# A fused tokenizer, attention and spline network: the hand-over between images re-cut, and a new timetable

## The chip, the cores and the metric

The kernel runs on one core of a Trainium2 chip. The figure of merit is the device time of one launch in microseconds, for all 32 images. A core has several engines that run their own instruction streams and meet only through semaphores: PE (TensorE, matrix products into the accumulator banks called PSUM), DVE (VectorE), ACT (ScalarE), POOL (GpSimd), and SP, which here only issues DMA transfers.
## The reference

For each of 32 images, 196 patches are projected to 192 channels and 77 text tokens are appended (273 tokens). Then comes one transformer block in which the feed-forward part is a two-layer spline network (192 to 512 to 192):

```python
h = _L0_tok_ref(x, L0_tok_W, L0_tok_b)                  # patches @ W.T + b
h = jnp.concatenate([h, txt], axis=1)                   # 273 tokens, 192 channels
h = h + _L0_attn_ref(_layernorm(h), ...)                # 12 heads, bias by distance bucket
h = h + _L0_ffn_ref(_layernorm(h), w1, w2)              # kan_layer(kan_layer(z, w1), w2)

def kan_layer(x, w):
    basis = bspline_basis(x)                            # 16 cubic spline values per element
    return jnp.einsum('ndk,odk->no', basis, w)
```

## The kernel before

The work of three images overlaps. One pass of the main loop (`body`, line 634) does the attention of image i, the spline network of image i-1, the residual addition of image i-2, and the tokenizer, the first normalization and the q, k, v projections of image i+1. The loop makes 29 passes; three passes before it and three behind it are written out with fewer parts.

A pass is made of steps. On PE they are: `pair` (scores of two head tiles), `pT` (transposes of the probabilities), `pv` (probabilities times values), `tok`, `yT`, `q`, `k`, `v`, `rT`, `proj`, `zT`, and for the spline network `slot g k` and `half k`, and `res`. The network's first layer has 12 slots (g = 0): for each, DVE writes spline values of two rows of channels into one of four `basis` buffers, and PE multiplies them in two halves (`half k`, then `slot 0 k`), 12 products each, into all four banks `pf[0]` to `pf[3]`, one bank for each block of 128 hidden channels (L850). The second layer has 32 slots (`slot 1 k`, `slot 2 k`) of 18 narrower products (L860, L864) into `pf[0]` and `pf[1]`.

Between the layers, ACT copies the four banks out (`hidden 0` to `hidden 3`, L1005), and ACT and DVE turn them into spline indices and values, in steps named `prep g a0`.. (ACT) and `prep g d0`.. (DVE), then `low g 0..3` (DVE, L1174). `hidden` waits until all twelve slots are done; `tok` uses banks `pf[2]` and `pf[3]` and therefore waits for `hidden 3`.

At the end of a pass ACT copies the second layer's result out of `pf[0]` and `pf[1]` into `yf` (`ffn_out`, two ACTIVATEs, L1013). At the head of the next pass PE turns it back to token order by six pairs of products into `pf[2]` and `pf[3]` (`res 0`, `res 1`, `res 2`, L878 and L880), DVE adds each to `hres` (L1208). `res 2` reuses the bank of `res 0` and waits for its addition. Then come `pair 0` and `half 0`.

`bias w` on DVE (L1087, L1098) adds the position bias to the scores and takes the row maximum; `scores u` on ACT (L938) is the exponential; `pT u` on PE needs it, and its copy on ACT is L949.

The order of all steps in the main loop is written out by hand: the table `PLACE` gives for each engine and kind of step the places in the pass, and `placed` sorts the steps by them. The passes outside the loop are ordered by `plan_body` from estimated durations and a hop between engines (`HOP`).

Of the kernel before, what the change touches and what calls it, by code (L numbers as in the profile page):

```python
# [61 lines left out]
HOP = 0.1  # L62
# [81 lines left out]
RING = [(kind, t) for kind, n in (("rT", 2), ("proj", NT), ("q", 2), ("k", 2), ("v", NT), ("zT", NT)) for t in range(n)]  # L144
# [6 lines left out]
BACK_KINDS = ("keep", "prep", "low", "half", "slot", "hidden", "ffn_out")  # L151
# [18 lines left out]
def tasks(has_pre, has_front, has_back, has_split, has_res):  # L170
# [21 lines left out]
    if has_back:  # L192
        add("pool", ("keep", 0), 0.7, 0.7, before("dve", ("proj", NT - 1)),
            ("dve", ("res", NT - 1)) if has_res else None)
    if has_front:
        add("pool", ("hb", 0), 1.6, 1.6, ("pool", ("keep", 0)) if has_back else None, before("dve", ("tok", NT - 1)),
            before("dve", ("ln", 1)))
        for w in range(2 * HALF_PAIRS):
# [6 lines left out]
            add("dve", ("bias", w), 2.75 if len(us) == 2 else 0.95, 2.8 if len(us) == 2 else 1.0, ("pe", ("pair", w)),  # L205
# [76 lines left out]
    if has_back:  # L282
        for g in range(3):
            for k in range(SLOTS[g]):
# [8 lines left out]
                if g == 0:  # L293
                    first = [before("act", ("ffn_out", 0)), ("dve", ("res", NT - 1))] if k == 0 else []
                    add("pe", ("half", k), 1.45, 1.5, ("dve", ("slot", g, k)), *first)
                add("pe", ("slot", g, k), 1.45 if g == 0 else 1.09, 1.5 if g == 0 else 1.2, ("dve", ("slot", g, k)),
                    ("pe", ("half", k)) if g == 0 else None,
                    ("act", ("hidden", 1)) if g == 1 and k == 0 else None)
        for b in range(HB):
            add("act", ("hidden", b), 0.46, 0.56, ("pe", ("slot", 0, SLOTS[0] - 1)), before("act", ("prep", 0, "a0")))  # L300
        add("act", ("ffn_out", 0), 0.78, 0.9, ("pe", ("slot", 2, SLOTS[2] - 1)),
            ("dve", ("prep", 0, "d1")) if has_front else None, ("act", ("prep", 0, "a11")) if has_front else None)
    if has_res:
        for n in range(NT):
            add("pe", ("res", n), 0.32, 0.42, before("act", ("ffn_out", 0)), ("dve", ("res", n - 2)) if n >= 2 else None)
            add("dve", ("res", n), 0.3, 0.35, ("pe", ("res", n)), before("pool", ("keep", 0)))
# [11 lines left out]
def chains(t, parts):  # L318
# [3 lines left out]
    for e, step in t:  # L322
        kind = step if step[0] in ("ln", "lnb") else "half" if step[0] == "slot" and e == "pe" else step[0]
        found.setdefault((e, kind), []).append((e, step))
# [7 lines left out]
def plan_body(*parts):  # L332
# [20 lines left out]
    while left:  # L353
        ready = []
        for k in left:
# [16 lines left out]
        "pair": (3, 7, 14, 21, 27, 34, 40, 44, 50, 56, 64, 72, 79, 85),  # L372
        "pT": (10, 12, 16, 19, 23, 26, 29, 32, 36, 41, 47, 49, 51, 54, 57, 59, 61, 63, 65, 71, 75, 78, 82, 86, 88,
            91),
        "pv": (18, 30, 39, 53, 55, 62, 69, 84, 92, 93),
        "rT": (90, 95),
        "proj": (98, 99, 102),
        "zT": (111, 112, 113),
        "tok": (52, 58, 60),
        "yT": (94, 96, 101),  # L380
        "q": (103, 104),
        "k": (105, 106),
        "v": (107, 108, 109),
        "half": (4, 6, 9, 13, 17, 22, 25, 31, 35, 38, 43, 46),
        "slot": (5, 8, 11, 15, 20, 24, 28, 33, 37, 42, 45, 48, 66, 67, 68, 70, 73, 74, 76, 77, 80, 81, 83, 87, 89,
            97, 100, 110, 114, 115, 116, 117, 118, 119, 120, 121, 122, 123, 124, 125, 126, 127, 128, 129),
        "res": (0, 1, 2),
    },
    "dve": {
        "bias": (6, 7, 10, 15, 16, 19, 20, 23, 27, 35, 46, 52, 58, 63),  # L390
        "rs": (22, 68),
        "rT": (69, 71),
        "proj": (75, 78, 81),
        "ln": (83, 60),
        "lnb": (87, 67),
        "tok": (31, 55, 56),
        "qs": (92, 95),
        "prep": (24, 25, 26, 28, 29, 30, 32, 33, 34, 36, 38, 50, 61, 64, 66, 70, 72, 74, 76, 77, 79, 82, 93, 96,
            102, 104, 105, 106, 113, 114, 115, 116, 117),
        "low": (37, 39, 40, 41, 84, 85, 86, 88, 118, 119, 120, 121),  # L400
        "slot": (2, 4, 5, 8, 9, 11, 12, 13, 14, 17, 18, 21, 42, 43, 44, 45, 47, 48, 49, 51, 53, 54, 57, 59, 62, 65,
            73, 80, 89, 90, 91, 94, 97, 98, 99, 100, 101, 103, 107, 108, 109, 110, 111, 112),
        "res": (0, 1, 3),
    },
    "act": {
        "scores": (0, 1, 2, 5, 7, 8, 11, 12, 14, 16, 19, 21, 22, 23, 27, 39, 40, 51, 56, 59, 60, 64, 65, 68, 69, 72),
        "pT": (3, 4, 6, 9, 10, 13, 15, 17, 18, 20, 24, 30, 34, 42, 46, 50, 55, 57, 58, 61, 63, 66, 67, 70, 73, 76),
        "pvc": (53, 78),
        "zT": (100, 101, 102),
        "yT": (80, 85, 87),  # L410
        "q": (91, 93),
        "k": (94, 95),
        "v": (97, 98, 99),
        "prep": (28, 31, 33, 35, 36, 37, 38, 41, 43, 44, 45, 47, 48, 49, 52, 54, 62, 71, 74, 75, 77, 79, 81, 82, 83,
            84, 86, 88, 89, 90, 92, 96, 103, 104, 105, 106, 107, 108, 109, 110, 111, 112, 113, 114, 115, 116, 117,
            119),
        "hidden": (25, 26, 29, 32),
        "ffn_out": (118,),
# [19 lines left out]
def build(nc, xT, txt, tok_w, tok_b, wqkv, wproj, proj_b, rpe, w1, w2, ident_in, mask_in, small_in, sel_in, out):  # L438
    with ExitStack() as ctx:
# [122 lines left out]
        s_ffn = sem("s_ffn")  # L562
# [101 lines left out]
        def _(eng):  # L664
# [19 lines left out]
            def body(i, has_txt, has_x, has_out):  # L684
# [10 lines left out]
                if has_out:  # L695
                    eng.wait_ge(s_res, i * NT)
# [13 lines left out]
        def _(eng):  # L710
# [116 lines left out]
            def back(i, step):  # L827
                kind = step[0]
                if kind in ("half", "slot"):
                    g, k = (0, step[1]) if kind == "half" else step[1:]  # L830
# [10 lines left out]
                    for half in ((0,) if kind == "half" else (1,) if g == 0 else (0, 1)):  # L841
                        hi, lo = (e[:, N * half:N * half + N, x] for x in (HI, LO))
                        if g == 0:
                            c = 2 * k + half
                            for b in range(HB):
# [21 lines left out]
                    if kind == "slot":  # L867
                        mm.then_inc(s_slot, 1)
                elif kind == "res":
# [3 lines left out]
                    if t == 0 and not (isinstance(i, int) and i + 2 >= B):  # L873
# [4 lines left out]
                    nc.tensor.matmul(dst[0:TT, 0:P], yf[:, 0, cols(t)], ident[:, :], start=True, stop=True)  # L878

                    mm = nc.tensor.matmul(dst[0:TT, P:C], yf[:, 1, cols(t)], sel[:, :], start=True, stop=True)  # L880
# [464 lines left out]
```

## Time and profile before

| | us |
|---|---|
| median of three runs | 4312.05 (4311.85 to 4315.04) |
| profiled execution | 4298.22 |
| its span, first to last instruction | 4296.4 |
| PE busy in the span | 3973.0 (92%) |
| DVE busy | 3227.4 (75%) |
| ACT busy | 2030.3 (47%) |
| mean granted clock of PE | 0.949 |

Busy shares say how much of the span an engine had an instruction in it. In the list of waits, a row names the engine and line that stood idle, and after the arrow what released it, with the total and the number of times. In a timeline, a bracket at the end of a row is idle time of the engine just before it. In a table of stretches, `PEclk` is the granted clock averaged over the stretch: 1.00 is 2.4 GHz, 0.50 is 1.2 GHz. HBM traffic is small (10 GB/s over the span).

### The profile page before, as it was taken

To read this page: it belongs to the slowest core of one execution; us is meant where nothing else is said; L and a number is where in the kernel's file an instruction comes from. 1 tells how busy PE (TensorE), PEld (TensorE's weight loads), DVE (VectorE), ACT (ScalarE), POOL (GpSimd) and SP (SyncE) were. 2 spreads that over 40 slices of the span, in tenths; PEclk is the share of its full clock that TensorE was granted. 3 is DMA by queue.
4 is the path that set the end of the run, shared out by engine and by line. 5 is a ranking of instruction groups with operands and counts; after the bars stand their busy time and mean duration, and the time that the engine had idled before them with its cause. 6 is when DMAs were issued, how large, how long until landed. Compare 5 with 4: busy or idle time off the path is not lost. (4 is left out here: it accounts for less than half of the span.)

```text
span 4296.4 us, 114197 instructions
## 1 busy us (share of the span) xinstructions
PE 3973.0 (92%) x42464; PEld 3056.9 (71%) x42464; DVE 3227.4 (75%) x7785; ACT 2030.3 (47%) x4869; POOL 151.1 (4%) x133
## 2 busy tenths in 40 slices
PE   4799999999999999999999999999999999999997
PEld 2576777776777777777777777777777777777776
DVE  5677778877778777778877778877778777778875
ACT  3554444554444544444554444554444554445542
POOL 0000000000000000000000000000000000000000
PEclk6699999999999999999999999999999999999998
DMA  3000000000000000000000000000000000000000
GB/s 151 1 7 10 10 4 10 10 7 10 10 4 10 10 7 10 10 4 10 10 7 10 10 4 10 10 7 10 10 4 10 10 7 10 10 4 10 4 2 5
DMA packets 18667, 49.63 MB, mean 12 GB/s; under 512 B 1818, under 2 KB 13552, under 8 KB 17872
## 3 DMA queue, kind: packets, MB, share of 16 engines
q1 hardware_dynamic: 18128, 42.11, 2.9%
q8 instruction: 379, 6.21, 0.6%
q14 instruction: 160, 1.31, 0.1%
HBM read 35.39 MB, written 6.71 MB: 10 GB/s over the span
## 5 line engine op out<-in xcount | busy, mean ns | idle before, releaser
L850 PE MATMUL pf<-basis,w_sb 128*128 128x273 f16 x9216 | 1255.8, 290 | 13.8 <-DVE basis L1195 12.3
L860 PE MATMUL pf<-basis,w_sb 128*64 128x273 f16 x16384 | 1165.5, 286 | 16.0 <-DVE basis L1200 16.0
L850 PEld LDWEIGHTS pf<-basis,w_sb 128*128 128x128 f16 x9216 | 890.1, 99 | 341.1 <-issue 90.9
L860 PEld LDWEIGHTS pf<-basis,w_sb 128*64 128x64 f16 x16384 | 914.1, 109 | 152.6 <-issue 47.1
L1087 DVE SCALAR_TENSOR_TENSOR ps<-masks,ps 128x176 f32<-128x176 f16 (+1 forms) x1536 | 491.2, 388 | 503.0 <-PE ps L765 499.9
L949 ACT ACTIVATE pT_sb<-pt 91x384 f32<-91x384 f32 (+1 forms) x832 | 396.7, 477 | 973.1 <-PE pt L778 963.8
L1200 DVE SCALAR_TENSOR_TENSOR basis<-idx,val 128x546 f32<-128x546 f16 x1024 | 705.7, 722 | 64.6 <-PE pf L864 55.9
L938 ACT ACTIVATE probs<-ps,nmax 128x273 f32<-128x273 f32 (+1 forms) x832 | 397.5, 481 | 724.8 <-DVE nmax L1098 506.9
L778 PE MATMUL pt<-ident,probs 128*91 128x128 f32 (+1 forms) x2496 | 448.3, 290 | 66.5 <-ACT pT_sb L949 62.0
L778 PEld LDWEIGHTS pt<-ident,probs 128*91 128x91 f32 (+1 forms) x2496 | 318.4, 164 | 203.2 <-issue 172.0
L765 PE MATMUL ps<-kx,q 32*128 32x277 f32 x1536 | 301.6, 470 | 58.1 <-ACT probs L938 57.0
L1098 DVE TENSOR_REDUCE nmax<-ps 128x1 f32<-128x273 f32 (+1 forms) x832 | 328.6, 432 | 2.2
L724 PE MATMUL pf<-tokw_sb,x_sb 128*91 128x192 f32 (+1 forms) x1152 | 253.6, 381 | 59.0 <-DVE h_sb L1033 27.6
L1174 DVE TENSOR_TENSOR val<-vtmp,val 128x546 f16<-128x546 f32 x384 | 280.2, 764 | 30.5 <-ACT val L997 27.6
L864 PE MATMUL pf<-basis,w_sb 128*64 128x273 f16 x2048 | 298.9, 285 | 0.0
L997 ACT ACTIVATE val<-vtmp 128x546 f16<-128x546 f32 x384 | 293.3, 809 | 3.9 <-DVE vtmp L1166 2.0
L991 ACT ACTIVATE idx<-x 128x546 f16<-128x546 f32 x384 | 229.3, 647 | 116.1 <-DVE basis L1200 116.1
L724 PEld LDWEIGHTS pf<-tokw_sb,x_sb 128*91 128x91 f32 (+1 forms) x1152 | 185.7, 167 | 105.8 <-DVE h_sb L1033 27.9
L791 PE MATMUL po<-pT_sb,v 91*32 91x128 f32 x4608 | 234.0, 289 | 10.6 <-ACT oT L955 8.9
L1087 DVE SCALAR_TENSOR_TENSOR ps<-ident,ps 128x128 f32<-128x128 f32 x768 | 236.3, 353 | 0.0
L765 PEld LDWEIGHTS ps<-kx,q 32*128 32x128 f32 x1536 | 121.8, 194 | 131.0 <-ACT probs L938 71.5
L1195 DVE SCALAR_TENSOR_TENSOR basis<-idx,val 128x273 f32<-128x273 f16 x512 | 193.0, 436 | 22.5 <-PE pf L850 22.2
(111 smaller groups left out, 3704.6 us busy)
## 6 DMA issues: line engine op xcount, KB each, us to landing
x_sb<-xT SPq DMA_DIRECT2D x32, 588.0 KB, 3.7
w_sb<-w SPq DMA_DIRECT2D x2, 6144.0 KB, 26.6
out<-hres SPq DMA_DIRECT2D x32, 204.8 KB
h_sb<-txt SPq DMA_DIRECT2D x32, 57.8 KB
tokw_sb<-tok_w SPq DMA_DIRECT2D x1, 576.0 KB
wqkv_sb<-wqkv SPq DMA_DIRECT2D x1, 432.0 KB
masks<-mask_in SPq DMA_DIRECT2D x1, 160.0 KB
wproj_sb<-wproj SPq DMA_DIRECT2D x1, 144.0 KB
```

Of the source, the lines that this page charges most:

```text
L724: mm = nc.tensor.matmul(tok_ps[t % 2][0:n, :], x_sb[:, c, TT * t:TT * t + n], tokw_sb[:, c, :], start=(c == 0), stop=(c == KP - 1))
L765: mm = nc.tensor.matmul(bank[:, 0:NX], q[rows, half, par, i0:i0 + P], kx[rows, half, :], start=True, stop=True)
L778: mm = nc.tensor.transpose(pt[0:TT, P * jb:P * jb + m], probs[0:m, u % S_BUF, cols(jb)], ident[0:m, 0:m])
L850: mm = nc.tensor.matmul(pf[b][:, 0:N], w, x, start=(c == 0 and n_ == 0), stop=(c == 23 and n_ == 2))
L860: nc.tensor.matmul(pf[m][side, 0:N], w[:, side], x, start=first_mm, stop=last_mm)
L864: mm = nc.tensor.matmul(pf[1][64 * half:64 * half + 64, 0:N], w2_16[:, c, 2 * P:2 * P + 64], e[:, N * half:N * half + N, LO], start=False, ...
L938: act(probs[0:m, u % S_BUF, :], ps[u % 2][0:m, 0:N], ACT.Exp, bias=nmax[0:m, u % S_BUF:u % S_BUF + 1], accum_out=rsum[0:m, sum_at(u):sum_a ...
L949: act(pT[:, u % PT_BUF, :].rearrange("p (b i) -> p b i", b=3)[:, :, 0:m], pt[0:TT, 0:3 * P].rearrange("p (b i) -> p b i", b=3)[:, :, 0:m], ...
L997: act(val16[:, g % 2, m, :, HI], vtmp[:, m, :], ACT.Copy).then_inc(s_ca, 1)
L1087: ve.scalar_tensor_tensor(s[:, j0:j0 + w], near, s[:, N + 2 - n:N + 3 - n], s[:, j0:j0 + w], ALU.mult, ALU.add).then_inc(s_fix, 1)
L1098: ve.tensor_reduce(nmax[0:m, u % S_BUF:u % S_BUF + 1], ps[u % 2][0:m, 0:N], AX_X, ALU.max, negate=True).then_inc(s_max, 1)
L1200: op = ve.scalar_tensor_tensor(basis[:, n % E_BUF, :], idx[:, st, m, :], IDX0 + k // 4, val[:, st, m, :], ALU.is_equal, ALU.mult)
```

## The change

1. The second layer's output leaves its two banks by two engines: ACT copies `pf[0]`, DVE copies `pf[1]` (a new DVE step, `ffn_out 1`).
2. The residual is one PE step of six products, tokens 0 to 181 in `pf[2]` and the rest in `pf[3]`, with no wait inside, and two DVE additions (91x384 and 91x192) in place of three. `half 0` waits for them only before its third bank.
3. In the last four first-layer slots (k from `EARLY` = 8), both halves of banks 0 and 1 come first (steps `early 8` to `early 11`), then both halves of banks 2 and 3 (steps `slot 0 8` to `slot 0 11`). `hidden 0` and `hidden 1` wait for `early 11` alone.
4. The values' projection `v` stands last in the ring of PE jobs that share three banks; `zT` comes before it.
5. `PLACE` is new for all steps, and `HOP` and some estimates, which order the passes outside the loop, differ.

```diff
-HOP = 0.1
+HOP = 0.16
+EARLY = 8
-RING = [... ("rT", 2), ("proj", NT), ("q", 2), ("k", 2), ("v", NT), ("zT", NT) ...]
+RING = [... ("rT", 2), ("proj", NT), ("q", 2), ("k", 2), ("zT", NT), ("v", NT) ...]
...
                     if kind == "half" and k == 0:
-                        wait(eng, s_ffn, i * 2)
-                        wait(eng, s_res, i * NT)
-
-                        eng.wait_ge(s_yTe, (i + 2 if not isinstance(i, int) else min(i + 2, B)) * NT)
+                        for m in range(2):
+                            wait(eng, s_ffn[m], i)
...
+                    halves, blocks = (0, 1), range(HB)
+                    if kind == "half" or g == 0 and k < EARLY:
+                        halves = (0,) if kind == "half" else (1,)
+                    elif g == 0:
+                        blocks = (0, 1) if kind == "early" else (2, 3)
+                    for half in halves:
...
+                            for b in blocks:
+                                if kind == "half" and k == 0 and b == 2:
+                                    wait(eng, s_res, i * 2)
...
                 elif kind == "res":
-                    t = step[1]
-                    eng.wait_ge(s_ffn, i * 2 + 2)
+                    for m in range(2):
+                        eng.wait_ge(s_ffn[m], i + 1)
...
-                    if t == 2:
-                        eng.wait_ge(s_res, i * NT + 1)
-                    dst = pf[2 + t % 2]
+                    for t in range(NT):
+                        dst, at = pf[2 + t // 2], C * (t % 2)
...
# ACT
-                    if b == 0:
-                        eng.wait_ge(s_slot, i * NSLOT + SLOTS[0])
-
+                    if b == 2:
+                        eng.wait_ge(s_slot, i * NSLOT + SLOTS[0])
+                    elif b == 0:
+                        eng.wait_ge(s_early, i + 1)
...
-                    for m in range(2):
-                        act(yf[:, m, :], pf[m][:, 0:N], ACT.Copy, scale=wback[:, 1:2]).then_inc(s_ffn, 1)
+                    act(yf[:, 0, :], pf[0][:, 0:N], ACT.Copy, scale=wback[:, 1:2]).then_inc(s_ffn[0], 1)
# DVE
+                elif kind == "ffn_out":
+                    eng.wait_ge(s_slot, (i + 1) * NSLOT)
...
+                    ve.tensor_scalar(yf[:, 1, :], pf[1][:, 0:N], wback[:, 1:2], None, ALU.mult).then_inc(s_ffn[1], 1)
...
 PLACE = {
...
-        "half": (4, 6, 9, 13, 17, 22, 25, 31, 35, 38, 43, 46),
+        "half": (2, 5, 8, 11, 15, 20, 24, 29),
+        "early": (34, 35, 36, 37),
```

On PE, at the head of the loop's pass, the order before is (pf are the network's banks, ps the scores, pt the transposes):

```order
L878 MATMUL pf<-ident,x 91x128
L880 MATMUL pf<-sel,x 91x64
L876 ISA
L878 MATMUL pf<-ident,x 91x128
L880 MATMUL pf<-sel,x 91x64
L570 ISA x3
L765 MATMUL ps<-kx,q 128x277 x2
L832 ISA
L570 REGISTER_ALU
L850 MATMUL pf<-basis,w_sb 128x273 x24
```

and now, from the last residual product on:

```order
L896 MATMUL pf<-ident,x 91x128
L897 MATMUL pf<-sel,x 91x64
L581 ISA x3
L776 MATMUL ps<-kx,q 128x277 x2
L843 ISA
L867 MATMUL pf<-basis,w_sb 128x273 x6
L581 REGISTER_ALU
L867 MATMUL pf<-basis,w_sb 128x273 x18
L784 ISA
L789 MATMUL pt<-ident,probs 91x128 x3
L843 REGISTER_ALU
L867 MATMUL pf<-basis,w_sb 128x273 x12
```

The wait for an addition between the residual's products (L876) is gone; a wait stands after the first six products of `half 0` (L581), and `pT 0` now stands directly behind the first slot.

On ACT, at the end of the pass, before:

```order
L991 ACTIVATE idx<-x 128x546 x4
L996 REGISTER_ALU
L997 ACTIVATE val<-vtmp 128x546
L996 REGISTER_ALU
L997 ACTIVATE val<-vtmp 128x546
L996 REGISTER_ALU
L997 ACTIVATE val<-vtmp 128x546
L1011 REGISTER_ALU
L1013 ACTIVATE x<-pf,wback 128x273 x2
L996 REGISTER_ALU
L997 ACTIVATE val<-vtmp 128x546
```

and now (v is the copy of the values, x<-pf,wback the copy of the layer's output):

```order
L1014 ACTIVATE val<-vtmp 128x546
L1013 REGISTER_ALU
L1014 ACTIVATE val<-vtmp 128x546
L926 ACTIVATE v<-ps 91x6x2x16
L1013 REGISTER_ALU
L1014 ACTIVATE val<-vtmp 128x546
L926 ACTIVATE v<-ps 91x6x2x16
L1029 REGISTER_ALU
L1030 ACTIVATE x<-pf,wback 128x273
L1013 REGISTER_ALU
L1014 ACTIVATE val<-vtmp 128x546
L926 ACTIVATE v<-pt 91x6x2x16
```

One of the two output copies has left ACT, and three copies of `v` have come in, two ahead of the output copy and one behind it.

On PE, from the end of the first layer to the tokenizer, before:

```order
L850 MATMUL pf<-basis,w_sb 128x273 x12
L773 REGISTER_ALU
L778 MATMUL pt<-ident,probs 91x128 x3
L756 REGISTER_ALU
L765 MATMUL ps<-kx,q 128x277 x2
L778 MATMUL pt<-ident,probs 91x102 x3
L719 ISA
L570 REGISTER_ALU
L724 MATMUL pf<-tokw_sb,x_sb 91x192 x6
```

and now:

```order
L867 MATMUL pf<-basis,w_sb 128x273 x12
L784 REGISTER_ALU
L789 MATMUL pt<-ident,probs 91x128 x3
L767 REGISTER_ALU
L776 MATMUL ps<-kx,q 128x277 x2
L802 MATMUL po<-pT_sb,v 32x128 x9
L811 MATMUL po<-pT_sb,v 32x17 x18
L730 ISA
L581 REGISTER_ALU
L735 MATMUL pf<-tokw_sb,x_sb 91x192 x12
```

Two `pv` steps (L802, L811) now stand between the last scores and the tokenizer, and the small-head transposes (91x102) went ahead of the last slot.

## Rows read from the trace of the kernel before

**Rows 1.** The page's head and busy line (busy us, share, instructions)

```profile
span 4296.4 us, 114197 instructions
PE 3973.0 (92%) x42464; PEld 3056.9 (71%) x42464; DVE 3227.4 (75%) x7785; ACT 2030.3 (47%) x4869; POOL 151.1 (4%) x133
```

**Rows 2.** Whom PE waited for in the loop's 29 passes: us, times, longest

```profile
PE pf L878 <- ACT x L1013: 51.3, 30, 3.4
PE ps L765 <- ACT probs L938: 49.1, 58, 1.5
PE pt L778 <- ACT pT_sb L949: 39.3, 87, 0.9
PE pf L878 <- DVE hres L1208: 23.8, 29, 0.9
PE pf L724 <- ACT x L1005: 14.5, 29, 0.6
PE po L791 <- ACT oT L955: 8.9, 29, 0.3
```

**Rows 3.** Stretches: length, busy (instructions) by engine, PEclk, DMA; loop, then two passes

```profile
324.56:4067.70 3743.14, 3554.50 (x38484) 2743.17 (x38484) 2867.62 (x7018) 1792.37 (x4379) 135.97 (x116) 0.97 0.03 8
2134.69:2262.07 127.38, 120.72 (x1327) 93.70 (x1328) 98.89 (x242) 61.82 (x152) 4.70 (x4) 0.99 0.03 9
2003.34:2134.69 131.35, 125.04 (x1328) 96.04 (x1328) 98.99 (x242) 61.83 (x152) 4.69 (x4) 0.95 0.03 8
```

**Rows 4.** The same view, short stretches around the clock's falls, and one between them

```profile
2001.50:2005.00 3.50, 1.15 (x12) 0.83 (x8) 2.84 (x5) 2.31 (x5) 0.00 (x0) 1.00 0.00 0
2005.00:2012.00 7.00, 6.85 (x30) 4.37 (x31) 5.23 (x17) 1.05 (x4) 1.29 (x2) 0.51 0.12 35
2056.00:2059.50 3.50, 1.31 (x10) 0.65 (x7) 1.19 (x3) 2.99 (x7) 0.00 (x0) 1.00 0.00 0
2059.50:2066.50 7.00, 6.54 (x34) 4.91 (x35) 6.32 (x16) 4.87 (x11) 0.00 (x0) 0.51 0.00 0
2066.50:2077.00 10.50, 9.42 (x104) 6.54 (x103) 8.62 (x18) 9.16 (x21) 0.00 (x0) 1.00 0.19 59
2189.00:2193.00 4.00, 3.85 (x15) 3.06 (x18) 3.65 (x9) 3.64 (x9) 0.00 (x0) 0.57 0.00 0
```

**Rows 5.** PE in order of time at a pass's end and head

```profile
2132.74 0.29 PE L864 MATMUL pf<-basis,w_sb 128*64 128x273 f16 x2
2134.69 0.45 PE L878 MATMUL pf<-ident,x 128*91 128x128 f32 x2 [1.65 <-ACT x L1013]
...
2136.52 0.46 PE L878 MATMUL pf<-ident,x 128*91 128x128 f32 x2 [0.86 <-DVE hres L1208]
...
2137.80 4.57 PE L850 MATMUL pf<-basis,w_sb 128*128 128x273 f16 x36
```

**Rows 6.** ACT in order of time at the same place

```profile
2129.41 2.31 ACT L991 ACTIVATE idx<-x 128x546 f16<-128x546 f32 x4 [4.00 <-DVE basis L1200]
...
2133.62 0.84 ACT L1013 ACTIVATE x<-pf,wback 128x273 f32<-128x273 f32 x2
```

**Rows 7.** DVE in order of time at the same place

```profile
2132.61 2.06 DVE L1174 TENSOR_TENSOR val<-vtmp,val 128x546 f16<-128x546 f32 x3
...
2139.03 1.27 DVE L1087 SCALAR_TENSOR_TENSOR ps<-masks,ps 128x176 f32<-128x176 f16 x4
...
2140.74 0.78 DVE L1098 TENSOR_REDUCE nmax<-ps 128x1 f32<-128x273 f32 x2
```

**Rows 8.** PE between the layers, in order of time

```profile
2186.44 0.74 PE L765 MATMUL ps<-kx,q 32*128 32x277 f32 x4 [1.46 <-ACT probs L938]
...
2204.48 1.18 PE L860 MATMUL pf<-basis,w_sb 128*64 128x273 f16 x16
```

**Rows 9.** Stretch of the second layer's first half; columns as in rows 3

```profile
2204.40:2242.50 38.10, 38.01 (x480) 29.11 (x480) 35.38 (x90) 21.55 (x55) 2.62 (x2) 1.00 0.01 2
```

**Rows 10.** PE in order of time, last but one pass (outside the loop)

```profile
4251.51 2.04 PE L860 MATMUL pf<-basis,w_sb 128*64 128x273 f16 x16 [14.49 <-DVE basis L1200]
```

More of the change, by code:

```diff
@@ L150 @@
 PRE_STEPS = {(kind, t) for kind in ("tok", "yT") for t in range(NT)} | set(PRE_JOBS) | {("qs", 0), ("qs", 1)} | {("ln", 0), ("lnb", 0)}
-BACK_KINDS = ("keep", "prep", "low", "half", "slot", "hidden", "ffn_out")
+BACK_KINDS = ("keep", "prep", "low", "half", "early", "slot", "hidden", "ffn_out")
 def ring_of(has_pre, has_front):
@@ L299, in tasks @@
-        for b in range(HB):
-            add("act", ("hidden", b), 0.46, 0.56, ("pe", ("slot", 0, SLOTS[0] - 1)), before("act", ("prep", 0, "a0")))
-        add("act", ("ffn_out", 0), 0.78, 0.9, ("pe", ("slot", 2, SLOTS[2] - 1)),
-            ("dve", ("prep", 0, "d1")) if has_front else None, ("act", ("prep", 0, "a11")) if has_front else None)
+                if g == 0 and k < EARLY:
+                    first = [before("act", ("ffn_out", 0)), before("dve", ("ffn_out", 1)), ("dve", ("res", 1))]
+                    add("pe", ("half", k), 1.45, 1.5, ("dve", ("slot", g, k)), *(first if k == 0 else []))
+                    add("pe", ("slot", g, k), 1.45, 1.5, ("dve", ("slot", g, k)))
+                elif g:
+                    add("pe", ("slot", g, k), 1.09, 1.2, ("dve", ("slot", g, k)),
+                        ("act", ("hidden", 1)) if g == 1 and k == 0 else None)
+                elif k == SLOTS[0] - 1:
+                    for m in range(EARLY, SLOTS[0]):
+                        add("pe", ("early", m), 1.45, 1.5, ("dve", ("slot", g, m)))
+                    for m in range(EARLY, SLOTS[0]):
+                        add("pe", ("slot", g, m), 1.45, 1.5, ("dve", ("slot", g, m)))
@@ L303, in tasks @@
+        for b in range(HB):
+            add("act", ("hidden", b), 0.46, 0.56, ("pe", ("slot", 0, SLOTS[0] - 1) if b >= 2 else ("early", SLOTS[0] - 1)),
+                before("act", ("prep", 0, "a0")))
+        for e, m in (("act", 0), ("dve", 1)):
+            add(e, ("ffn_out", m), 0.4, 0.5, ("pe", ("slot", 2, SLOTS[2] - 1)),
+                ("dve", ("prep", 0, "d1")) if has_front else None, ("act", ("prep", 0, "a11")) if has_front else None)
     if has_res:
[L304 to L306 removed]
+        add("pe", ("res", 0), 0.95, 1.05, before("act", ("ffn_out", 0)), before("dve", ("ffn_out", 1)))
@@ L307, in tasks @@
+        for n in range(2):
+            add("dve", ("res", n), 0.31 if n else 0.5, 0.36 if n else 0.55, ("pe", ("res", 0)), before("pool", ("keep", 0)))
     for k, (us, ready, needs) in t.items():
@@ L322, in chains @@
     for e, step in t:
-        kind = step if step[0] in ("ln", "lnb") else "half" if step[0] == "slot" and e == "pe" else step[0]
+        kind = step if step[0] in ("ln", "lnb") else "half" if step[0] in ("slot", "early") and e == "pe" else step[0]
         found.setdefault((e, kind), []).append((e, step))
@@ L371 @@
     "pe": {
[L372 to L383, printed above, removed]
@@ L388 @@
+        "early": (34, 35, 36, 37),
+        "res": (0,),
     },
     "dve": {
[L390 to L403, printed above, removed]
+        "bias": (3, 8, 11, 12, 15, 19, 21, 25, 31, 43, 48, 56, 61, 67),
+        "rs": (68, 73),
+        "rT": (71, 76),
+        "proj": (80, 82, 83),
+        "ln": (88, 64),
+        "lnb": (92, 69),
@@ L419 @@
+        "hidden": (20, 21, 38, 40),
+        "ffn_out": (117,),
     },
@@ L828, in back @@
                 kind = step[0]
-                if kind in ("half", "slot"):
-                    g, k = (0, step[1]) if kind == "half" else step[1:]
+                if kind in ("half", "early", "slot"):
+                    g, k = step[1:] if kind == "slot" else (0, step[1])
                     n = SLOT0[g] + k
```

95 lines of the change are left out of this document (56 added, 39 removed).

## The prediction

> **What bounds the kernel now.** I read the page first [rows 1]: PE is busy for 3973.0 of 4296.4 us, DVE for 75%, ACT for less than half. So PE's stream is the time, and three things can shorten it: fewer products, less waiting, or a faster clock. The products stay as they are (the same 24 first-layer halves, 32 second-layer slots, six residual pairs), so I look at the other two.
>
> Next the waits of PE inside the loop [rows 2]. They add up to 51.3 + 49.1 + 39.3 + 23.8 + 14.5 + 8.9 = 186.9 us, over 29 passes 6.4 us each. Two places hold nearly all. At a pass's head the residual waits 1.65 us for ACT's output copies and 0.86 us for DVE's first addition [rows 5]: 2.5 us. Between the layers PE waits the rest, 3.9 us, the longest piece 1.46 us before a score step [rows 8]; `tok` there waits for `hidden 3` (L724 <- L1005).
>
> Last the stretches [rows 3, 4]. The loop's 3743.14 us make 129.07 us a pass, but passes differ with the same instructions: 127.38 us at a mean clock of 0.99, 131.35 us at 0.95 [rows 3]. The clock is 1.00 nearly everywhere and falls to the lower level, 1.2 GHz, in two places: from 2005.0 (6.9 us of it), directly behind a 3.5 us stretch in which PE was busy for 1.15; and from 2059.5 (6.9 us), behind a stretch with 1.31 of 3.5 busy [rows 4]. They are the same two places as the waits. In the shorter pass the first fall is missing and the second is 3.4 us long (clock 0.57 over 4 us). So 13.7 us of low clock against 3.4, and 3.97 us of time: 0.385 us for each us at the lower level. The mean pass then has 3.4 + (129.07 - 127.38) / 0.385 = 7.8 us of low clock, which costs 3.0 us. The waits cost twice, once as idle time, once through the clock that falls behind them.
>
> **The floor of a pass.** 127.38 less 1.3 (its 3.4 us low) less 6.4 of waits is 119.7 us. From the busy time it is 120.72 less half of 3.4 = 119.0. I take 119.3. The new pass is 119.3 + its waits + what the clock costs.
>
> **The head of the pass** (parts 1, 2, 4). I walk the queues with durations of the trace; zero is the end of the twelfth slot of the layer's second half (2128.6, where DVE's last basis started 0.05 us later). ACT can start its four index steps at 0.8 (2129.41) [rows 6]; they and three value steps took until 5.0, when the two output copies began, and PE, done at 4.4, stood until 6.1 [rows 5, 6]. Now two copies of `v` (0.3 us each by their part) stand before the output copy: it starts at 5.6 and, alone, takes 0.47 and ends at 6.1. DVE's copy of the other bank has no row; the nearest are an ACT copy of the same size (0.42) and a DVE reduction over the same 273 columns from the same kind of bank, 0.78 for two. Between 0.2 and 0.8 I take 0.4. It stands behind the first `low` step, at 4.8, when PE's last slot is just done, so DVE doesn't stand for it, and it ends at 5.2: ACT's copy is the later one at any value in the range. PE meanwhile has `v 1` and `v 2` behind its last slot, 0.7 us each, until 5.8. It waits 0.4 for ACT where it waited 1.65, and the residual's wait of 0.86 is gone: all six products run in 1.3 us, 6.3 to 7.6. `pair 0` follows (0.7).
>
> What is late next is DVE. Behind its output copy are three `low` steps at 0.66 (2.06 for three, overlapped) [rows 7], the last waiting for ACT's last value step (6.8), so until 7.6; then the first basis, ready at 8.5, where PE arrives at 8.35: a wait of 0.2. Then the two additions, done at 9.3, where `half 0` reaches its third bank (six products, 0.73): 0.1. Then `bias 0`: its six steps and two reductions take 2.4 from start to end [rows 7], and the exponential can start 2.17 behind their start. `pT 0` now stands right behind `slot 0 0`: PE is there at 11.6, the exponential is done at 11.85, 0.35 more. DVE makes the second basis only then: 0.2. Sum of new waits: 0.4 + 0.2 + 0.1 + 0.35 + 0.2 = 1.25 against 2.5. They are short, the longest 0.4, and lie apart.
>
> **Between the layers** (part 3). Before, `hidden 0` could start only after all twelve slots, and until the first product of layer two, at 2204.48 [rows 8], PE had only `pT`, `pair`, `pv` and `tok` to lay under the chain through ACT and DVE, with 3.9 us of holes. Now the chain starts at the end of `early 11`, and PE has four slots more to lay under it, 5.9 us in sum (three of the same length took 4.57 with the last one's tail [rows 5]). Zero at that end. PE: `pair 6`, `pT 9`, `pv 2`, then four slots with `pT 10` to `pT 12` and `pair 7` between, until 9.8; `pT 13`, `pair 8`, two `pv`, until 12.3; three `tok` of 2 us, until 18.3; `pair 9`, `pT 14`, until 19.5. ACT: `hidden 0, 1` until 1.2; a score copy; `prep a0` at 1.8; scores 12 done at 3.5, and `pair 7` comes at 3.8; scores 14 done at 9.75, `pair 8` at 10.3; `hidden 3` done at 11.7, `tok` at 12.4; value steps to 17.5 with scores 15 and 16 among them. DVE: last `low` done at 18.3, first basis of layer two ready at 19.3. So every wait that I can see is met, by 0.2 to 0.7 us. As margins of 0.2 don't all hold, I take 0.5 us of waits here for 3.9.
>
> **The rest of the pass.** In the stretch that follows DVE was busy 35.38 of 38.10 us, PE 38.01 [rows 9]. In the new order this stretch gets the ninth `bias` and one `rs` (2.4 + 0.6 on DVE) and loses the second normalization (1.4 + 0.9), and gets 3.4 us of attention on PE for 3.6 of `v` and `zT`. So DVE has about 36 of 38 us. It starts with no basis in hand. I walked it: DVE stands 1.3 us in sum for PE, and its first basis for the layer's second half comes 0.8 us before PE wants it. Nothing is lost, with little to spare. For this and for the waits in the first layer that I can't see I add 1.0 us.
>
> New waits: 1.25 + 0.5 + 1.0 = 2.75 us. With no fall of the clock, the pass is 119.3 + 2.75 = 122.05, 7.0 less than 129.07; times 29 that is 203.6 us.
>
> **Outside the loop.** In the last pass but one, with no attention to fill, PE stands 14.49 us for the first basis of layer two [rows 10]. Four slots' second pass (5.9 us) now lies under it: about 6 us less. The output copies and additions at the very end give 1. The other passes are ordered anew by the planner; I put them between -6 and +6 and take 0. Together 7.
>
> The sum is made against the profiled execution, 4298.22 us: 4298.2 - 203.6 - 7 = 4087.6. The median of the runs was 13.8 higher than the profiled execution, and I leave that difference as it is: 4101. I forecast 4100.
>
> **Rivals.**
>
> *The clock goes on falling* (18%). Between the layers ACT and DVE pass work back and forth, margins are 0.2 us, and there are many small waits; the waits are shorter, the falls stay. For it: in the stretch of 2066.5 to 2077.0 [rows 4] PE was busy only 9.42 of 10.5. Against it: the clock stood at 1.00 in that very stretch, and both falls stand behind stretches under 40% busy. One fall of 3.4 us a pass costs 1.3: 29 x 1.3 = 38, so 4138. If all 7.8 us stay, the gain is the idle time alone: 3.65 x 29 + 7 = 113, so 4199. The Trainium skill, "TensorE: Matmul & The Clock Gate", section "A second HAM failure mode: psum-queue depth-cycling", says that short idles between groups of products, often enough, make the clock swing between its levels. That rule speaks for this rival, since the change turns few long waits into more short ones; the stretch just named does not show it.
>
> *DVE becomes the bound* (12%). It must do its 99 us [rows 3] in 122 and not 129, and the stretch of rows 9 has 36 of 38. Were its durations 5% longer under the denser traffic, 1.8 us would come on top of a 0.8 us slack there and 1 us between the layers: 2 to 3 us a pass, 4159 to 4188.
>
> *Slower* (4%). The in-order queues between the layers lock: a score copy on ACT stands behind a `prep` step that waits for DVE, DVE stands in `bias` for a `pair` that waits for that score. It decides once the new waits pass 2.75 + 7.2 = 10 us a pass, or with the falls of today kept, 6.9 us. The price then: twice what stands between the layers today (7.8 us), the head's 1.25, and 10 us of low clock (3.9), a pass of 132.2: 29 x 3.2 = 92 more, 4397. Against it: `tok` and the two `pv` wait for nothing later than `hidden 3`, and they are 7.2 us of cover.
>
> *No change* (3%). The changed order moves waits elsewhere: 6.4 us of waits and the falls remain, 4305.
>
> **How the numbers follow.** The forecast has 63%. Its own range is 4060 to 4130: floor 119.0 and waits 1.75, or 119.7 and waits 3.5, each with the edges. The range for 8 in 10 takes in one or two falls and most of DVE's case: 4055 to 4185. A measurement here can tell 0.2%, 9 us, from no change. Faster: 63 + 18 + 12 = 93%; same 3%; slower 4%.
>
> **What would show it.** Right: a pass near 122 us; the loop's clock at 0.99 to 1.00, with no stretch at 0.51; the wait of the residual's products for ACT near 0.4 and none for DVE between them; new small waits at `pT 0`, the first half and its third bank; `tok`'s wait for `hidden` gone; 8 to 9 us before the second layer in the last pass but one. Wrong: stretches at half clock in most passes; DVE as releaser of second-layer products; waits for score copies of over 1 us between the layers.

## The result, and the profile after

The changed kernel takes 4008.16 us (median of four runs, 4006.76 to 4010.88) against 4313.11 us before: a ratio of 0.9293, with a 95% interval of 0.9277 to 0.9309. That is 305 us less. I had forecast 4100 with 4055 to 4185; the direction and the mechanism held, the size did not, and the range missed the time by 47 us. The step that failed is the sum of the new waits: 2.75 us a pass forecast, 0.84 measured.

The page's head and busy line of the changed kernel, which answer to [rows 1]:

```profile
span 4005.5 us, 114106 instructions
PE 3856.1 (96%) x42464; PEld 2977.8 (74%) x42464; DVE 3221.7 (80%) x7785; ACT 2033.4 (51%) x4837; POOL 205.1 (5%) x133
```

PE executes the same 42464 products, but in 117 us less of busy time. That is mostly the clock: a product counts as busy longer when the clock is low (the two passes of [rows 3] execute the same products in 120.72 us with 3.4 us of low clock and in 125.04 with 13.7). The other 174 us of the span are idle time that is gone.

The stretches of the changed kernel, with the columns of [rows 3]: the 29 passes of the loop, then one pass of it.

```profile
317.25:3792.55 3475.30, 3450.36 (x38484) 2673.56 (x38484) 2861.92 (x7018) 1796.46 (x4350) 188.77 (x116) 1.00 0.03 9
2114.79:2234.74 119.95, 118.91 (x1328) 92.09 (x1328) 98.78 (x243) 62.04 (x151) 6.62 (x4) 1.00 0.03 9
```

A pass takes 119.84 us where it took 129.07, and the mean granted clock of the loop is 1.00. In windows of 0.5 us no pass shows a low clock at all; before, every pass did. All passes are now alike (119.46 to 119.95 us), where they went from 127.2 to 131.4.

Whom PE waited for in the same 29 passes, the answer to [rows 2]:

```profile
PE pf L896 <- ACT x L1030: 9.4, 28, 0.4
PE pt L789 <- ACT probs L955: 7.9, 29, 0.3
PE pf L867 <- DVE basis L1212: 6.7, 24, 0.4
PE pf L896 <- DVE x L1225: 0.9, 1, 0.9
PE pf L896 <- issue: 0.4, 2, 0.2
```

Six kinds of wait with 186.9 us have become three with 24 that matter, and all are at the head of the pass. The waits between the layers, the larger half before, don't appear. PE at the head, in order of time, which answers to [rows 5]:

```profile
2113.65 0.81 PE L756 MATMUL pt<-wqkv_sb,yT 96*91 96x192 f32 x4
2114.79 0.45 PE L896 MATMUL pf<-ident,x 128*91 128x128 f32 x2 [0.33 <-ACT x L1030]
...
2116.07 0.74 PE L776 MATMUL ps<-kx,q 32*128 32x277 f32 x4
2117.17 3.12 PE L867 MATMUL pf<-basis,w_sb 128*128 128x273 f16 x24 [0.36 <-DVE basis L1212]
2120.56 0.56 PE L789 MATMUL pt<-ident,probs 128*91 128x128 f32 x3 [0.28 <-ACT probs L955]
```

ACT and DVE at the same place, the answers to [rows 6, 7]:

```profile
2109.35 2.31 ACT L1008 ACTIVATE idx<-x 128x546 f16<-128x546 f32 x4 [2.05 <-DVE basis L1217]
2111.56 1.48 ACT L1014 ACTIVATE val<-vtmp 128x546 f16<-128x546 f32 x2
...
2114.08 0.48 ACT L1030 ACTIVATE x<-pf,wback 128x273 f32<-128x273 f32 x1
```

```profile
2113.21 0.48 DVE L1225 TENSOR_SCALAR x<-pf,wback 128x273 f32<-128x273 f32 x1
...
2115.30 0.77 DVE L1191 TENSOR_TENSOR val<-vtmp,val 128x546 f16<-128x546 f32 x1 [0.28 <-ACT val L1014]
2116.31 0.80 DVE L1212 SCALAR_TENSOR_TENSOR basis<-idx,val 128x273 f32<-128x273 f16 x2 [0.24 <-DVE val L1191]
2117.03 0.55 DVE L1230 TENSOR_TENSOR hres<-pf,hres 91x384 f32<-91x384 f32 x1
2117.50 0.34 DVE L1233 TENSOR_TENSOR hres<-pf,hres 91x192 f32<-91x192 f32 x1
```

ACT's output copy starts 4.7 us behind its first index step (I had walked 4.8) and lasts 0.48 (0.47). DVE's copy of the other bank takes 0.48, is done at 2113.69, and is not the one waited for. The two residual additions end at 2117.84; the third bank of `half 0` starts about then, and no wait shows.

Between the layers, PE from the last slot but one to the second layer, the answer to [rows 8]:

```profile
2163.44 1.64 PE L867 MATMUL pf<-basis,w_sb 128*128 128x273 f16 x12
2164.92 0.49 PE L789 MATMUL pt<-ident,probs 128*91 128x128 f32 x3
2165.34 0.74 PE L776 MATMUL ps<-kx,q 32*128 32x277 f32 x4
2166.00 0.86 PE L802 MATMUL po<-pT_sb,v 91*32 91x128 f32 x18
2166.68 0.54 PE L811 MATMUL po<-pT_sb,v 91*32 91x17 f32 x36
2167.15 6.19 PE L735 MATMUL pf<-tokw_sb,x_sb 128*91 128x192 f32 x36
2173.27 0.74 PE L776 MATMUL ps<-kx,q 32*128 32x277 f32 x4
2173.94 0.56 PE L789 MATMUL pt<-ident,probs 128*91 128x128 f32 x3
2174.51 1.17 PE L877 MATMUL pf<-basis,w_sb 128*64 128x273 f16 x16
```

Not one bracket. DVE's first basis of the second layer starts at 2173.66 and takes 0.7 us, so it is there at 2174.4 and PE uses it at 2174.51: the margin that I had walked as 0.2 us is 0.1, and it holds in all 29 passes.

### The profile page after: what moved, and what is told of

Its sections match the earlier page's. It is cut to its first block and busy times, and to the rows that moved or that the text cites. A ratio compares the mean times of both kernels' runs of the same rounds, so it can differ in the third digit from the quotient of the medians.

```text
span 4005.5 us, 114106 instructions
## 1 busy us (share of the span) xinstructions
PE 3856.1 (96%) x42464; PEld 2977.8 (74%) x42464; DVE 3221.7 (80%) x7785; ACT 2033.4 (51%) x4837; POOL 205.1 (5%) x133
## 5 line engine op out<-in xcount | busy, mean ns | idle before, releaser
L867 PE MATMUL pf<-basis,w_sb 128*128 128x273 f16 x9216 | 1209.9, 285 | 18.6 <-DVE basis L1212 17.5
L867 PEld LDWEIGHTS pf<-basis,w_sb 128*128 128x128 f16 x9216 | 867.4, 97 | 322.3 <-issue 57.4
L877 PEld LDWEIGHTS pf<-basis,w_sb 128*64 128x64 f16 x16384 | 898.6, 109 | 165.2 <-DVE basis L1217 43.1
L1014 ACT ACTIVATE val<-vtmp 128x546 f16<-128x546 f32 x384 | 302.3, 812 | 43.2 <-DVE vtmp L1185 41.7
L776 PE MATMUL ps<-kx,q 32*128 32x277 f32 x1536 | 290.0, 454 | 13.6 <-ACT probs L955 12.4
L735 PE MATMUL pf<-tokw_sb,x_sb 128*91 128x192 f32 (+1 forms) x1152 | 205.1, 336 | 45.0 <-DVE h_sb L1050 28.2
L1277 POOL TENSOR_TENSOR rstd<-rstd,small 91x3 f32<-91x3 f32 x64 | 84.2, 1316 | 2848.4 <-DVE rstd L1067 2848.4
L802 PE MATMUL po<-pT_sb,v 91*32 91x128 f32 x4608 | 225.0, 282 | 0.6 <-ACT pT_sb L966 0.6
L735 PEld LDWEIGHTS pf<-tokw_sb,x_sb 128*91 128x91 f32 (+1 forms) x1152 | 158.1, 142 | 80.4 <-DVE h_sb L1050 28.5
```

What stands on the lines that cost most here:

```text
L735: mm = nc.tensor.matmul(tok_ps[t % 2][0:n, :], x_sb[:, c, TT * t:TT * t + n], tokw_sb[:, c, :], start=(c == 0), stop=(c == KP - 1))
L776: mm = nc.tensor.matmul(bank[:, 0:NX], q[rows, half, par, i0:i0 + P], kx[rows, half, :], start=True, stop=True)
L867: mm = nc.tensor.matmul(pf[b][:, 0:N], w, x, start=(c == 0 and n_ == 0), stop=(c == 23 and n_ == 2))
L877: nc.tensor.matmul(pf[m][side, 0:N], w[:, side], x, start=first_mm, stop=last_mm)
L1014: act(val16[:, g % 2, m, :, HI], vtmp[:, m, :], ACT.Copy).then_inc(s_ca, 1)
```

## The experiments

Unless said otherwise, a median is of four runs and its ratio is to the kernel before on the same chip in the same batch (4314.58, 4312.55 and 4298.63 us in the three batches). Differences between two new kernels are mostly across batches and good to some us: hop_old, with the changed kernel's loop on another chip, took 2.5 us less than the changed kernel. In the table, "waits" is the idle time of PE in a mean pass (in pieces of over 0.15 us), and "low" the time at the lower clock in it (the missing clock summed over windows of 0.5 us, twice over), both of the loop's 29 passes of the profiled run.

| kernel | median us | pass | waits | low |
|---|---|---|---|---|
| before | 4313.11 | 129.07 | 6.33 | 7.89 |
| fill_head | 4262.38 | 127.74 | 5.18 | 4.36 |
| fill_both | 4363.60 | 131.46 | 5.91 | 7.77 |
| head_only | 4254.66 | 127.57 | 5.98 | 5.51 |
| early_old | 4202.84 | 126.49 | 6.04 | 2.47 |
| v_early | 4123.92 | 123.74 | 3.31 | 3.53 |
| no_head | 4061.21 | 121.45 | 1.56 | 1.88 |
| plan_plain | 4381.07 | 131.97 | 6.68 | 9.06 |
| plan_early | 4248.99 | 128.04 | 4.46 | 6.94 |
| changed kernel | 4008.16 | 119.84 | 0.84 | 0.00 |
| hop_old | 4005.71 | 119.89 | 0.82 | 0.12 |
| late_out | 4006.74 | 119.74 | 1.20 | 0.00 |
| tuned | 3989.11 | 119.16 | 0.29 | 0.00 |

The theory: a wait costs its length and, where PE stands for much of a short stretch, a fall of the clock behind it. Its rivals: only idle time counts; many short waits bring the clock down as well; the new order as a whole did it, and the parts are worth nothing by themselves.

**Products in a wait (fill_head).** On the kernel before, at the first residual step:

```diff
-                    eng.wait_ge(s_ffn, i * 2 + 2)
                     eng.wait_ge(s_hid, i * HB + HB)
...
+                    if t == 0 and not isinstance(i, int):
+                        for n_ in range(12):
+                            nc.tensor.matmul(pf[2][:, 0:N], w2_16[:, 0, 0:P], w1_16[:, 0, 0:N], start=True, stop=True)
+                    eng.wait_ge(s_ffn, i * 2 + 2)
```

> The kernel before, with twelve products more per pass on PE (constant weights times constant weights into the free bank pf2, overwritten afterwards), put where PE stands 1.65 us for the output copies; nothing else moves. Theory (the clock falls because of the waits, and costs by itself): the products lie inside the wait (12 x 0.12 = 1.5 us) and add no time, the fall at the head of the pass is gone (4.3 of the 7.8 us of low clock a pass), so 4.3 x 0.385 = 1.6 us a pass less, 29 x 1.6 = 46: about 4266, PEclk of the loop from 0.97 to 0.985. Rival (the clock does not hang on this wait, only idle time counts): 4312 or some us more.

Measured: 4262.38, ratio 0.9888 (0.9872 to 0.9905). PE does 348 products more, and the launch is 52 us shorter. This is the clock by itself: no step was made faster or moved. The fall at the head is left in one pass of 29, where it had been in 19. The fall between the layers is left in 24 (before: 29). The stretch of the loop (the first row of [rows 3] had 0.97):

```profile
322.89:4027.47 3704.58, 3548.86 (x38819) 2750.72 (x38820) 2868.65 (x7018) 1791.76 (x4379) 135.84 (x116) 0.98 0.03 9
```

"Only idle time counts" is out.

**Products in both waits (fill_both).** The same, and `fill` before `pair 8` (8 products) and before `pT 12` (6), behind a wait for `hidden 0`.

```diff
+                        if t == 8:
+                            fill(i, 1, 8)
...
+                    if u == 12:
+                        fill(i, 1, 6)
```

> As fill_head, and also 8 products before the score pair 8 and 6 before the transposes 12 (into pf0, once hidden 0 has been copied out), inside the waits between the layers. Theory: both falls go, 3.0 us a pass less than before, about 4225, PEclk of the loop at 1.00, with the waits (idle plus filling) as they were. Rival (the second fall comes from many small waits and stays): as fill_head, 4266.

Measured: 4363.60, 1.0104 (1.0082 to 1.0125): slower, a miss: about 4225 was expected. The reason is a hole that I had not foreseen. PE at the head of a pass:

```profile
2547.84 0.29 PE L875 MATMUL pf<-basis,w_sb 128*64 128x273 f16 x2
2550.50 1.34 PE L887 MATMUL pf<-w_sb 128*128 128x273 f16 x10 [2.37 <-issue]
2553.41 0.64 PE L887 MATMUL pf<-w_sb 128*128 128x273 f16 x2 [1.57 <-issue]
```

PE stands 2.37 us before the filling products and 1.57 us within them, for nothing that the profile shows. So the waits at the head grew to 3.9 us here (3.5 in the mean, 2.5 before), and the clock fell in or behind them at the head of every pass. In fill_head a hole of 0.7 to 1.3 us stands at the second place only. Both are right behind the loop's branch. In a mean pass the waits (5.91) and the low clock (7.77) are then nearly those of the kernel before, and PE's busy time, with 26 products more, is 125.4 us against 122.6: that is why it is slower. Between the layers the filling worked: the fall there is left in 5 passes of 29, where fill_head had it in 24.

**The head's parts alone (head_only).** The old order and ring, with parts 1 and 2:

```diff
-        "res": (0, 1, 2),
+        "res": (0,),
...
-        "res": (0, 1, 3),
+        "ffn_out": (118.5,),
+        "res": (2.5, 3),
```

> The kernel before with parts 1 and 2 alone (output copied by two engines, residual as one step), the old timetable and ring, no early steps. Theory: waits at the head from 2.5 to about 1.3 us (ACT still late with its value steps), and the fall behind them gone: 1.2 + 1.6 = 2.8 us a pass less, 29 x 2.8 = 81: about 4231. Rival (clock unaffected): 4277. Rival (the timetable did it, these parts nothing): 4312.

Measured: 4254.66, 0.9865 (0.9849 to 0.9882), 60 us of the 81. The fall at the head is left in 6 passes. ACT is still the late one, as expected, with 1.3 us:

```profile
PE ps L776 <- ACT probs L955: 64.7, 80, 1.5
PE pf L896 <- ACT x L1028: 36.1, 28, 1.4
PE pf L867 <- DVE basis L1210: 7.1, 23, 0.4
```

What is missing went to the fall between the layers, which lasted 6.8 us in 11 passes, before in 5.

**The head's parts undone (no_head).** The changed kernel, with ACT copying both banks and the residual in three steps:

```diff
-        "res": (0,),
+        "res": (0, 0.1, 0.2),
...
-        "ffn_out": (118,),
-        "res": (1, 2),
+        "res": (-2, -1, 0.5),
```

> The changed kernel with parts 1 and 2 undone: ACT copies both banks, the residual in three steps with the wait for DVE's first addition; the rest of the new timetable kept. Theory: 0.4 us more wait for ACT and 0.86 for DVE, 1.3 us a pass, 4008 + 38 = 4046, and if the clock falls behind them up to 1.6 a pass more, 4092. Rival (the new timetable hides them): 4008 to 4015.

Measured: 4061.21, 0.9421 (0.9405 to 0.9436): 53 us more than the changed kernel, inside the theory's 38 to 84. PE and the stretches in one of its passes:

```profile
2016.33 0.45 PE L894 MATMUL pf<-ident,x 128*91 128x128 f32 x2 [0.69 <-ACT x L1030]
...
2018.16 0.45 PE L894 MATMUL pf<-ident,x 128*91 128x128 f32 x2 [0.86 <-DVE hres L1225]
```

```profile
2014.50:2018.00 3.50, 2.11 (x16) 1.63 (x13) 2.41 (x4) 2.48 (x6) 0.00 (x0) 1.00 0.00 0
2018.00:2025.00 7.00, 6.84 (x31) 4.25 (x32) 6.29 (x19) 0.58 (x2) 0.86 (x2) 0.55 0.12 35
```

Two waits of 1.55 us in sum, and the clock at the lower level from 2018 on. With the same waits in every pass it fell in 13 and stayed up in 16. Passes without a fall take 120.65 us, with one of 3.4 us 122.0, with 6.8 us 123.6: 1.35 to 1.5 for each 3.4 us. The new order did not hide these waits.

**Early banks in the old order (early_old).** head_only and part 3, with few places moved:

```diff
-        "half": (4, 6, 9, 13, 17, 22, 25, 31, 35, 38, 43, 46),
+        "half": (4, 6, 9, 13, 17, 22, 25, 31),
+        "early": (35, 37, 38, 42),
...
-        "hidden": (25, 26, 29, 32),
+        "hidden": (22.1, 22.2, 29, 32),
```

> head_only plus part 3, in the old timetable but for the places of early 8 to 11, slots 8 to 11, hidden 0 and 1 and the first steps of layer two's preparation (a0, d0, d1), which move up. Theory (part 3 pays by cover, 5.9 us of slots under the chain, and the fall behind the waits between the layers goes with them): the 3.9 us of waits there shrink to 1.5 or less and the fall mostly goes, 3.5 us a pass less than head_only: 4255 - 100 = 4155, PEclk of the loop above 0.99. Rival (what counts is the whole new order of steps, not the early banks): within 20 us of head_only, 4235 to 4255.

Measured: 4202.84, 0.9763 (0.9739 to 0.9787), 52 us less than head_only where I expected 100. The waits did not shrink at all (6.04 against 5.98). One moved: PE now stands for the basis of an early slot, since DVE is not ahead far enough in that order.

```profile
2262.72 3.13 PE L868 MATMUL pf<-basis,w_sb 128*128 128x273 f16 x24 [1.56 <-DVE basis L1213]
2272.41 0.74 PE L777 MATMUL ps<-kx,q 32*128 32x277 f32 x4 [0.73 <-ACT probs L956]
```

But they lie further apart, and the low clock fell from 5.51 to 2.47 us a pass; 11 passes of 29 have no fall, with 6.2 to 6.5 us of waits in each. That is as much waiting as in the kernel before. So the sum of the waits doesn't decide by itself, nor does their number.

The falls also moved. Between the layers only 5 passes still have one (head_only: 28). At the head it is 14, where head_only had 6, with the same wait for the output copy, 1.29 us, in both:

```profile
2218.84 0.45 PE L897 MATMUL pf<-ident,x 128*91 128x128 f32 x2 [1.29 <-ACT x L1031]
```

Why it falls there more often in this run is open.

**v in its old place (v_early).** The changed kernel, with the old ring and

```diff
-        "v": (120, 126, 127),
+        "v": (105.1, 105.2, 105.3),
...
-        "v": (114, 116, 119),
+        "v": (96.1, 96.2, 96.3),
```

> The changed kernel with part 4 undone: v directly behind k again, in the ring, on PE and on ACT. Theory: two v steps (1.4 us of PE work) no longer lie behind the last slot and ACT's output copy comes 0.5 us earlier, so PE waits about 0.9 us more at the head, 29 x 0.9 = 26, and as no_head fell in half of its passes with 1.5 us of waits there, some falls: 4034 to 4055. Rival (v's place is without effect since ACT's copy, not PE's work, sets the head): 4008.

Measured: 4123.92, 0.9568 (0.9548 to 0.9588), 116 us more than the changed kernel, where I expected 26 to 47. The wait for the output copy is 1.36 us as foreseen; a second one I had not seen:

```profile
PE ps L756 <- ACT q L921: 41.2, 28, 1.5
PE pf L896 <- ACT x L1030: 38.1, 28, 1.4
```

In the old ring `v 0` takes the bank of `q 1`, which ACT copies last in the new order. The clock fell behind that wait in 19 passes, and behind the head's in two.

**The planner's hop (hop_old).** `HOP = 0.1` in the changed kernel.

> The changed kernel with HOP back at 0.1: the loop is the same, only the planner's order of the passes outside it differs. Theory: the 7.3 us that the passes before the loop gained and the 7.8 of the pass behind it come from fewer waits of the other parts, not from HOP; within 5 us of 4008. Rival (HOP's order made them): 4015 to 4024.

Measured: 4005.71, 0.9295 (0.9275 to 0.9315), the same as the changed kernel. HOP earned nothing.

**The order left to the planner (plan_early, plan_plain).**

```diff
-        plans[whole] = placed(*whole)
+        plans[whole] = plan_body(*whole)
```

and in plan_plain also `EARLY = 12`, with `hidden 0` waiting for the twelfth slot.

> The changed kernel with the loop's order left to the planner (greedy, from estimated durations) and not to the hand-written table; early banks kept. Theory: the parts alone don't fix the order, and the planner's leaves waits of 1 to 4 us a pass between the layers and at the head: 4040 to 4150. Rival (the table is worth nothing beside the parts): 4008.

> As plan_early, without early steps (all four banks in order, hidden 0 waits for all twelve slots). Theory: early banks are worth more where the order is made around them than in early_old (52 us): 60 to 120 us slower than plan_early. Rival (early is worth as little as in the old table, or nothing): 0 to 50 us slower.

Measured: 4248.99, 0.9876 (0.9853 to 0.9900), and 4381.07, 1.0188 (1.0164 to 1.0212). Both expectations missed: plan_early is 99 us above the slow end of its 4040 to 4150, and the early banks are worth 132 us in the planner's order, more than the 60 to 120 expected. The hand-written table is worth another 241 us over the planner's with the same parts: 3.6 us a pass of waits, and 6.9 us of low clock.

plan_plain also bears on the rival of many short waits. Between its layers no wait is over 0.98 us, but four lie close together:

```profile
2099.27 0.74 PE L776 MATMUL ps<-kx,q 32*128 32x277 f32 x4 [0.47 <-ACT probs L955]
2100.40 0.53 PE L789 MATMUL pt<-ident,probs 128*91 128x128 f32 x3 [0.39 <-ACT pT_sb L966]
2101.71 0.54 PE L789 MATMUL pt<-ident,probs 128*91 128x128 f32 x3 [0.78 <-ACT pT_sb L966]
2102.91 0.92 PE L789 MATMUL pt<-ident,probs 128*91 128x128 f32 x3 [0.67 <-ACT pT_sb L966]
```

In every pass the clock fell at this place, for 6.8 or 10.2 us. So short waits do bring it down when they lie close together; the rival is out only for waits that lie apart.

**One wait of known length (late_out), and the last waits (tuned).** tuned is the changed kernel with four places moved:

```diff
-        "pT": (4, 9, 12,
+        "pT": (5.5, 9, 12,
...
-        "slot": (0, 4, 5, 6,
+        "slot": (0, 2.5, 5, 6,
...
-        "scores": (0, 2, 3,
+        "scores": (0, 0.5, 3,
...
-        "v": (114, 116, 119),
+        "v": (114, 117.5, 119),
```

late_out is tuned with ACT's `ffn_out` at 119.5, behind everything.

> The changed kernel with four places moved in the loop: DVE makes the second basis before bias 0, PE does half 1 before the transposes 0, ACT does scores 1 before the copy of transposes 0, and its output copy before the second copy of v. Theory: the waits left at the head (0.35 for the output copy, 0.33 for scores 0, 0.28 for the basis, 0.9 us in all) shrink to about 0.3, 0.5 us a pass, 29 x 0.5 = 15 us: 3993. Rival (DVE's chain is full there and the wait only moves to pair 1 or half 2): 4008.

> The kernel tuned with ACT's output copy moved behind the last value step and the last copy of v: one wait of some 1.3 us at the head of each pass and no other. Theory (what makes the clock fall is how much of a short stretch PE stands, not how many waits there are): a single wait of 1.3 us is below the 1.5 of no_head, where half the passes fell, so at most a few passes fall: 29 x 1.2 = 35 more than tuned, 4024, to 4040 with falls in a third. Rival (any single wait of over 1 us brings the clock down, as at v_early with 1.36): 0.47 x 3.4 = 1.6 more a pass, 4070.

Measured: tuned 3989.11 (five runs, 3988.76 to 3990.20), 0.9257 (0.9241 to 0.9274). It beats both kernels; it is 19 us under the changed one, and its waits are 0.29 us a pass. late_out 4006.74, 0.9319 (0.9296 to 0.9342). Its waits and its loop:

```profile
PE pf L896 <- ACT x L1030: 34.8, 29, 1.3
```

```profile
315.50:3787.90 3472.40, 3437.56 (x38484) 2674.99 (x38484) 2907.22 (x7019) 1795.95 (x4351) 144.41 (x116) 1.00 0.03 9
```

A single wait of 1.2 us a pass, and the clock falls in no pass. It costs 18 us, not 35: 0.58 us a pass for 0.91 more of waiting, since PE's busy time is 7 us less in the loop. So a single wait of over 1 us is not enough by itself to bring the clock down. It can be part of it: behind the 1.29 us at the head of early_old it fell in 14 passes.

## Why the prediction was wrong in size

By its own steps:

- **Waits cost twice: right.** fill_head shows the second cost by itself. What a us at the lower level costs is best read from passes of one kernel, their waits taken off. In the kernel before, passes with 3.4, 6.8, 10.2 and 13.7 us of low clock then take 120.90, 122.33, 123.66 and 125.19 us: 0.41 us for each us. The other kernels with falls of different length give 0.39 to 0.44, plan_early alone 0.53. I had 0.385, because I compared two passes as wholes, and the slower one had 0.35 us less of waits ([rows 3]; 6.47 and 6.12 us). So the clock cost 3.3 us a pass (0.41 times 7.89) and not 3.0.
- **The floor: 119.3 was near for the old order and 0.3 too high for the new one.** The passes of the kernel before, carried on to no low clock, give 119.5, and the 11 passes of early_old without a fall take 119.4, waits taken off. The changed kernel takes 119.00 and late_out 118.54, with the same products. So the order of the steps is itself worth half a us or more; what it is made of (the waits of under 0.15 us are not in the sum) is not shown. That 119.0 from the busy time met the new floor is luck: it rests on 0.5 us for each us of low clock. Clock and floor together gave 3.74 us a pass (122.74 less 119.00) where the sum had 3.37 (129.07 - 6.4 - 119.3): 11 us over the loop.
- **The head: the places right, the sum a third too large.** Walked 1.25 us; measured 0.84 (0.33 for ACT, 0.36 for the basis, 0.28 for scores 0 in the pass shown; the one for the basis is shorter in half of the passes). The wait for the third bank (0.1) and that for the second basis (0.2) don't show.
- **Between the layers: the walk was right, the allowance was the error.** The walk found no wait and I put 0.5 us there; there is none.
- **The 1.0 us for waits that I could not see was the largest error, and the step that failed.** There are none. DVE was busy 35.78 of 38 us in the stretch that I feared for; the forecast was 36 of 38, without loss, and so it was. With the head, 1.91 us of waits too many, 55 us of the 64 by which the loop was missed (2.21 x 29).
- **Outside the loop: 7 us forecast, 23 measured.** The pass before the end waits 8.87 us and not 14.49 for its second layer, as said. But the passes before the loop also became 7.3 us shorter (it starts at 317.25, not 324.56), and the pass behind it 7.8 (121.41, not 129.18). I had put these at nothing. hop_old shows that HOP is not the cause. The early banks are most of it: head_only and early_old differ outside the loop by them alone, and early_old is 4.7 us shorter ahead of the loop (318.89, 323.55) and 12.9 behind it (213.3, 226.2), the shorter wait among them. PE's busy time outside the loop fell by 12.8 us with the same products (418.5 to 405.7), so part of it is again the clock (0.89 to 0.94 behind the loop).
- **The 13.8 us between profile and median: wrong to carry over.** Profiled against profiled (4298.2 and 4007.3) the gain is 291 us, in the medians 305. In the batches the kernel before took 4294 to 4315 us, with a mean clock of 0.951 in the shortest run and 0.942 in the longest, so its profiled execution was one with less low clock than the median. The changed one, whose clock doesn't fall in the loop, had profile and median within 1 us.

The loop's 64, 16 outside it and 14 for this make 94; the miss was 92, the rest is rounding and the 0.9 us between profile and median. The range was too narrow on the fast side: its lower end came from 1.75 us of waits at the least, more than the head alone turned out to have.

**The rivals.** "The clock goes on falling" did not happen. The Trainium skill, "TensorE: Matmul & The Clock Gate", section "A second HAM failure mode: psum-queue depth-cycling", has short idles between groups of products make the clock swing. The changed kernel has three a pass and no swing; no_head, with 1.55 us of them close together, has it in 13 of 29. So that rule is borne out only where the short idles lie close together, as in plan_plain, where it swings in every pass. DVE did not become the bound, and the in-order queues did not lock. The planner's orders show that the danger was real: with the same parts they leave 4.46 us of waits, and without the early banks the kernel is slower than before.

**Which part earned what.** They don't add up singly. Undoing the head's parts costs 53 us, v's place 116, the table 241 (against this planner). In the old order the head's parts earn 60, the early banks 52 more; in the planner's order the early banks earn 132. Undoing the early banks alone in the new table was not tried.

## What to carry to other kernels

Where one engine's stream is the time and its clock hangs on its activity, read the granted clock in short stretches beside the waits: the price of a wait is its length and the fall behind it. Filling a wait paid in fill_head, where the products fitted into it; waits further apart went with less low clock in early_old. Splitting one wait and nothing else was not tried. Where a walk of the in-order queues has met every wait, an allowance for the unseen belongs in the range, on both sides, and not in the likeliest value. The range must stay wide even so: this walk was right, but those for v_early and early_old each missed a whole wait of 1.5 us. Judge a part of such a change in an order made for it where you can: the early banks earned 52 us in the old order and 132 in the planner's, the head's parts about the same in the old and the new (60 and 53).

## What the runs showed that I had not expected

- Twelve useless products a pass made the launch 52 us shorter (fill_head).
- The same products, with 14 more elsewhere in the loop, stood behind holes of 2.4 and 1.6 us for nothing that the profile names, right behind the loop's branch (fill_both). The cause is open.
- Waits of nearly one length are not alike: 1.47 us before `v`, with 32-bit products on both sides, brought the clock down in 19 passes of 29 (v_early). At the head, behind the same 16-bit products, 1.36 us did in 2 (v_early), but 1.29 us in 6 (head_only) and in 14 (early_old); 1.2 us, behind two `v` steps, in none (late_out). So neither the length alone nor the products just before the wait decide. What does stays open.
